# The first stage of a pre-norm attention and gated-MLP layer: slots of one chunk with fixed lags, and the even chunks normalised on GpSimd

### What does this kernel compute?

```python
def layernorm(x): return (x - mean(x)) / sqrt(var(x) + 1e-5)

def attn(h):                      # h: (2, 4096, 2048)
    qf, kf = h @ Wq.T, h @ Wk.T   # rank 64, the same for all 16 heads
    p = softmax(qf @ kf.T)
    v = h @ Wv.T
    return (p @ v) @ Wo.T

def ffn(h):
    g = silu(h @ W1.T) * (h @ W3.T)      # 8192 wide
    return walsh_hadamard(g) @ W2.T

x = x + attn(layernorm(x))
x = x + ffn(layernorm(x))
```

### Which lines change?

Each engine's program of the first stage is written as slots, one per chunk. ScalarE takes rstd for two chunks at a time (one Ln and one Exp on two columns), and in slot s copies out the transposes of chunk s-4 and, in every fourth slot, the qf/kf of group (s-10)/4. VectorE takes the statistics of chunk s and one row maximum of score s-11 in each slot, instead of four maxima in every fourth. TensorE's score matmuls of a group are spread behind the transposes of the next two groups. GpSimd normalises the even chunks 0 to 28, behind its issue of all the loads; VectorE normalises the last two chunks, 30 and 31. Odd chunks up to 29 stay on ScalarE. The arithmetic is the same.

```diff
@@ -121,6 +121,7 @@
         s_nmr = sem("s_nmr")
         s_nmD = sem("s_nmD")
         s_nmA = sem("s_nmA")
+        s_nmP = sem("s_nmP")
         s_T = sem("s_T")
         s_Te = sem("s_Te")
         s_K = sem("s_K")
@@ -185,6 +186,15 @@
             for jc in range(4, NJ):
                 load_x(jc)
 
+            def norm_pool(jc):
+                e.wait_ge(s_rs, 2 * (jc // 2) + 2)
+                yv = y_tok[:, :, jc, :]
+                e.tensor_scalar(yv, yv, mv[:, jc, 0:1], rstd[:, jc:jc + 1],
+                                ALU.subtract, ALU.mult).then_inc(s_nmP, 1)
+
+            for jc in range(0, NJ - 2, 2):
+                norm_pool(jc)
+
             def load_wv(i):
                 e.dma_start(out=wv_sb[i % 4].rearrange("p c q -> p (c q)"),
                             in_=wvH[i, :, :]).then_inc(s_wv[i % 4], 16)
@@ -280,11 +290,12 @@
                 e.wait_ge(s_out[k], 16 * 8)
 
         def act_program(e):
-            def rs(jc):
-                e.wait_ge(s_mv, jc + 1)
-                e.activation(lnv[:, jc:jc + 1], mv[:, jc, 1:2], AF.Ln, bias=eps_t[:, :]).then_inc(s_rs, 1)
-                e.wait_ge(s_rs, 2 * jc + 1)
-                e.activation(rstd[:, jc:jc + 1], lnv[:, jc:jc + 1], AF.Exp, scale=-0.5).then_inc(s_rs, 1)
+            def rs(b):
+                two = slice(2 * b, 2 * b + 2)
+                e.wait_ge(s_mv, 2 * b + 2)
+                e.activation(lnv[:, two], mv[:, two, 1], AF.Ln, bias=eps_t[:, :]).then_inc(s_rs, 1)
+                e.wait_ge(s_rs, 2 * b + 1)
+                e.activation(rstd[:, two], lnv[:, two], AF.Exp, scale=-0.5).then_inc(s_rs, 1)
 
             def norm_act(jc):
                 e.wait_ge(s_nmr, jc // 2 + 1)
@@ -309,18 +320,15 @@
                 e.copy(kf[0:64, g * 512:(g + 1) * 512], bank[4][64:128, :]).then_inc(s_kf, 1)
 
             e.wait_ge(s_cst, N_CST)
-            for jc in range(NJ):
-                rs(jc)
-                if jc >= 1 and (jc - 1) % 2 == 1:
-                    norm_act(jc - 1)
-                if jc >= 2:
-                    t_evict(jc - 2)
-                if jc % 4 == 2 and jc >= 4:
-                    kf_evict(jc // 4 - 1)
-            norm_act(NJ - 1)
-            t_evict(NJ - 2)
-            t_evict(NJ - 1)
-            kf_evict(NG - 1)
+            for slot in range(2, NJ + 7):
+                if slot % 2 == 0 and slot <= NJ:
+                    rs((slot - 2) // 2)
+                if slot % 2 == 1 and 3 <= slot < NJ:
+                    norm_act(slot - 2)
+                if 4 <= slot < NJ + 4:
+                    t_evict(slot - 4)
+                if slot % 4 == 2 and slot >= 10:
+                    kf_evict((slot - 10) // 4)
 
             for hf in range(2):
                 if hf == 1:
@@ -400,14 +408,15 @@
                 e.bn_aggr(mv[:, jc, :], bn[jc % 2][:, :, :]).then_inc(s_mv, 1)
 
             def norm(jc):
-                e.wait_ge(s_rs, 2 * jc + 2)
-                if jc % 2 == 0:
-                    yv = y_tok[:, :, jc, :]
-                    e.tensor_scalar(yv, yv, mv[:, jc, 0:1], rstd[:, jc:jc + 1],
-                                    ALU.subtract, ALU.mult).then_inc(s_nmD, 1)
-                else:
-                    e.scalar_tensor_tensor(nmr[:, jc:jc + 1], mv[:, jc, 0:1], -1.0,
-                                           rstd[:, jc:jc + 1], ALU.mult, ALU.mult).then_inc(s_nmr, 1)
+                e.wait_ge(s_rs, 2 * (jc // 2) + 2)
+                yv = y_tok[:, :, jc, :]
+                e.tensor_scalar(yv, yv, mv[:, jc, 0:1], rstd[:, jc:jc + 1],
+                                ALU.subtract, ALU.mult).then_inc(s_nmD, 1)
+
+            def neg_mean(jc):
+                e.wait_ge(s_rs, 2 * (jc // 2) + 2)
+                e.scalar_tensor_tensor(nmr[:, jc:jc + 1], mv[:, jc, 0:1], -1.0,
+                                       rstd[:, jc:jc + 1], ALU.mult, ALU.mult).then_inc(s_nmr, 1)
 
             def row_max(n, ic, g, b):
                 e.wait_ge(s_S, n + 1)
@@ -435,18 +444,18 @@
                 e.wait_ge(s_l, hf + 1)
                 e.reciprocal(linv[:, 4 * hf:4 * hf + 4], bank[4][:, 0:4]).then_inc(s_linv, 1)
 
-            for jc in range(NJ):
-                stats(jc)
-                if jc >= 1:
-                    norm(jc - 1)
-                if jc % 4 == 3 and jc >= 4:
-                    for ic in range(4):
-                        n = 4 * (jc // 4 - 1) + ic
-                        row_max(n, ic, jc // 4 - 1, 5 + n % 3)
-            norm(NJ - 1)
-            for ic in range(4):
-                n = 4 * (NG - 1) + ic
-                row_max(n, ic, NG - 1, 5 + n % 3)
+            for slot in range(NJ + 11):
+                if slot < NJ:
+                    stats(slot)
+                if slot % 2 == 0 and 2 <= slot < NJ:
+                    neg_mean(slot - 1)
+                if slot == NJ:
+                    norm(NJ - 2)
+                    norm(NJ - 1)
+                if slot >= 11:
+                    g, ic = divmod(slot - 11, 4)
+                    n = 4 * g + ic
+                    row_max(n, ic, g, 5 + n % 3)
             max_row(0, 4)
             for k in range(8):
                 for m in range(4 * k, 4 * k + 4):
@@ -502,8 +511,10 @@
                 return y_tok[:, dc // 4, jc, (dc % 4) * 128:(dc % 4 + 1) * 128]
 
             def transposes(jc):
-                if jc % 2 == 0:
-                    e.wait_ge(s_nmD, jc // 2 + 1)
+                if jc >= NJ - 2:
+                    e.wait_ge(s_nmD, jc - NJ + 3)
+                elif jc % 2 == 0:
+                    e.wait_ge(s_nmP, jc // 2 + 1)
                 else:
                     e.wait_ge(s_nmA, jc // 2 + 1)
                 for h in range(2):
@@ -529,13 +540,13 @@
                 e.matmul(bank[b], qf[0:64, ii * 128:(ii + 1) * 128], kf[0:64, j * 512:(j + 1) * 512],
                          start=True, stop=True).then_inc(s_S, 1)
 
-            def scores0(g):
-                e.wait_ge(s_kf, kf_count(g))
-                for ic in range(4):
-                    n = 4 * g + ic
-                    if n >= 3:
-                        e.wait_ge(s_rm, n - 2)
-                    score(n, ic, g, 5 + n % 3)
+            def score0(g, ic):
+                n = 4 * g + ic
+                if ic == 0:
+                    e.wait_ge(s_kf, kf_count(g))
+                if n >= 3:
+                    e.wait_ge(s_rm, n - 2)
+                score(n, ic, g, 5 + n % 3)
 
             def max_transpose(hf, b):
                 e.wait_ge(s_mb, 2 * hf + 2)
@@ -563,13 +574,21 @@
             e.wait_ge(s_idt, 48)
             for jc in range(NJ):
                 transposes(jc)
+                if jc % 4 == 0 and jc >= 8:
+                    score0(jc // 4 - 2, 0)
+                    score0(jc // 4 - 2, 1)
+                if jc % 4 == 1 and jc >= 8:
+                    score0(jc // 4 - 2, 2)
                 if jc % 4 == 1 and jc >= 4:
                     kq(jc // 4 - 1)
-                if jc % 4 == 2 and jc >= 4:
-                    scores0(jc // 4 - 1)
+                if jc % 4 == 2 and jc >= 8:
+                    score0(jc // 4 - 2, 3)
+            for ic in range(3):
+                score0(NG - 2, ic)
             kq(NG - 1)
-            scores0(NG - 1)
-            e.wait_ge(s_kf, kf_count(NG - 1))
+            score0(NG - 2, 3)
+            for ic in range(4):
+                score0(NG - 1, ic)
             max_transpose(0, 4)
 
             for hf in range(2):
```

### What did one profiled run look like?

How to read it: one execution, slowest core, us unless ns; L and a number is a source line. 1 busy time by engine, 2 the same in 40 slices (tenths; PEclk the granted TensorE clock), 3 DMA queues, 4 the chain that set the end, 5 groups by cost and what they waited for, 6 DMA issues and landing times.

```text
span 2100.7 us, 23477 instructions; the slowest of 8 cores (2095.0 to 2100.7 us)
## 1 busy us (share of the span) xinstructions
PE 1957.2 (93%) x9187; PEld 906.5 (43%) x9368; DVE 364.2 (17%) x523; ACT 402.2 (19%) x588; POOL 136.7 (7%) x249
## 2 busy tenths in 40 slices
PE   3555999999999999999999999999996999999999
PEld 2333444444444444444444444444442344444444
DVE  6663170500044101010010100100100000000000
ACT  4664303111111211111111111111111730000000
POOL 4000000000100000000000000000001001010100
PEclk8666999999999999999999999999998999999999
DMA  9920000845272688777777877877879238192740
GB/s 147 159 27 1 1 1 1 147 92 107 50 192 116 77 100 96 96 90 91 99 88 90 99 88 91 99 91 89 97 94 109 48 81 160 44 167 70 129 108 25
DMA packets 69865, 186.71 MB, mean 89 GB/s; under 512 B 7680, under 2 KB 24064, under 8 KB 67200
## 3 DMA queue, kind: packets, MB, share of 16 engines
q0 software_dynamic: 47568, 134.76, 42.3%
q1 hardware_dynamic: 17584, 42.05, 16.4%
q10 hardware_dynamic: 4608, 8.39, 1.1%
HBM read 286.36 MB, written 16.78 MB: 144 GB/s over the span
## 4 chain that ended last, share of the span: by engine, by line
PE 91%; DMA 3%; issue 2%; ACT 2%; DVE 2%; POOL 0%; DVEq 0%; ACTq 0%; SPq 0%; POOLq 0%
PE pp L720 21%; PE pp L685 21%; PE pp L676 21%; PE pp L601 8%; PE pp L654 5%; PE pp L630 5%; PE pp L591 3%; PE pp L524 2%; PE pp L696 1%; PE pp L665 1%; DMA arena<-xT 1%; PE pp L514 1%; DVE bn L398 1%; ACT arena L302 1%; ACT arena L292 1%
## 5 line engine op out<-in xcount | busy, mean ns | idle before, releaser
L676 PE MATMUL pp<-arena 128*128 128x512 bf16 x2007 | 460.0, 379 | 2.2
L685 PE MATMUL pp<-arena 128*128 128x512 bf16 x2007 | 460.0, 379 | 2.2
L720 PE MATMUL pp<-arena 128*128 128x512 bf16 x2007 | 450.9, 380 | 3.1 <-ACT arena L380 0.7
L720 PEld LDWEIGHTS pp<-arena 128*128 128x128 bf16 x2048 | 196.3, 98 | 252.5 <-issue 25.9
L685 PEld LDWEIGHTS pp<-arena 128*128 128x128 bf16 x2048 | 200.4, 98 | 241.6
L676 PEld LDWEIGHTS pp<-arena 128*128 128x128 bf16 x2048 | 200.3, 98 | 241.4
L492 DVE TENSOR_TENSOR arena<-arena,pp 128x512 bf16<-128x512 bf16 x128 | 88.0, 687 | 821.0 <-PE pp L685 808.1
L362 ACT ACTIVATE arena<-pp 128x512 bf16<-128x512 f32 x128 | 76.4, 597 | 764.0 <-PE pp L676 745.5
L601 PE MATMUL pp<-arena 128*128 128x512 bf16 x751 | 166.6, 379 | 1.0 <-issue 0.2
L514 PE MATMUL pp<-idt_t,arena 128*128 128x128 bf16 x512 | 52.5, 289 | 94.1 <-ACT arena L292 76.5
L601 PEld LDWEIGHTS pp<-arena 128*128 128x128 bf16 x768 | 74.5, 98 | 91.6 <-issue 3.4
(11 more groups left out here) (57 smaller groups left out, 759.4 us busy)
## 6 DMA issues: line engine op xcount, KB each, us to landing
arena<-w1H POOLq DMA_DIRECT2D x64, 512.0 KB, 5.6
arena<-w3H POOLq DMA_DIRECT2D x64, 512.0 KB, 5.6
arena<-w2H POOLq DMA_DIRECT2D x64, 512.0 KB, 7.4
arena<-xT POOLq DMA_DIRECT2D x32, 512.0 KB, 51.2
arena<-arena SPq DMA_DIRECT2D x128, 128.0 KB, 9.7
arena<-wvH POOLq DMA_DIRECT2D x16, 512.0 KB, 5.2
arena<-woH POOLq DMA_DIRECT2D x4, 2048.0 KB, 25.2
arena<-xT SPq DMA_DIRECT2D x8, 1024.0 KB, 5.9
```

The costliest lines, as they stand in the source:

```text
L676: mm = e.matmul(bank[u % 2], w1_sb[a % 4][:, c, :], y2[:, c, tt * 512:(tt + 1) * 512], start=(c == 0), stop=(c == 15))
L685: mm = e.matmul(bank[2 + u % 2], w3_sb[a % 4][:, c, :], y2[:, c, tt * 512:(tt + 1) * 512], start=(c == 0), stop=(c == 15))
L720: mm = e.matmul(bank[4 * (p % 2) + tc], hp[:, b, (4 * tg + tc) * 128:(4 * tg + tc + 1) * 128], w2_sb[q % 16][:, b % 4, :], start=(b == 0), ...
```

### How fast was the old version?

| | before |
|---|---|
| time, median of 3 runs | 2102.14 us (2101.77 to 2102.56) |
| profiled execution, its own time | 2102.24 us |
| its span on the slowest core | 2100.7 us (cores: 2095.0 to 2100.7) |
| TensorE busy / VectorE / ScalarE / GpSimd | 1957.2 / 364.2 / 402.2 / 136.7 us |
| mean granted TensorE clock | 0.964 of full speed |

### What was predicted before the run?

Without lockstep the fullest engine bounds the first stage: slot 6 at 35 us, 32 slots taking 122 us, 8 us for the last group, 165 us instead of 207.5. That gives 2063 us, 8 in 10 between 2050 and 2080.

### What happened to the run time?

Faster: a run takes 0.64% less time than it did.

Without the executions in which a whole die runs some per cent longer at a lower granted clock, the changed kernel takes 2088.0 us (median of eight runs, 2082.95 to 2097.05) beside 2101.8 us before on the same chip (seven runs, 2101.32 to 2102.56). The ratio is 0.9936, 95% interval 0.992 to 0.9953, a gain of 0.6%. The likeliest time given was 2063 us, the range 2050 to 2080 us; no run lies in it. The profiled execution took 2092.85 us; its slowest core spans 2091.3 us, the fastest 2075.0.

What follows compares the result with a forecast made beforehand.

Steps and rivals of the forecast that it cites:

- fixed lags: First stage: each wait becomes one for work several slots old, ending the lockstep of about 6.2 us a chunk.
- the fullest engine: First stage: VectorE about 3.5 us per chunk, ScalarE about 3.4, TensorE as much or a little more; 3.8 us taken.
- the forecast 165: End of first stage: second stage's first scores at 165 us instead of 207.5, a gain of 42 us.
- 3 us guessed for it: Start of first stage: GpSimd's normalisation of chunk 0, issued after its last load at 26.1 us, guessed at 3 us.
- 3.8 us a slot: First stage: pace claimed for each slot; the remaining 32 slots take 122 us, to 157 us.
- Each wait is for work several slots old: First stage: claim that the change removes the engines' lockstep, leaving only the fullest engine; 3.8 us a slot.
- The danger: First stage: GpSimd normalisation of 13 us or more ends the kernel at 2135 us; slower by over 0.2%, chance 0.06.
- break-even: First stage: GpSimd normalisation length at which the change neither gains nor loses, put near 10.5 us.
- slot 6: Start of first stage: slot put at 35 us, after ScalarE's first copy at about 31 us; 32 slots remain.
- a tail of 19 us: End of first stage, slow case: fifteen GpSimd normalisations end at 221 us, the tail at about 240 us.
- all later work is released by the first stage: After the first stage: the gain of 42 us stays, less a few for imperfect slots, giving 2063 us.

### Why the prediction missed

The main cause of the small gain is the move of the even chunks' normalisation to GpSimd. The slots alone, with the even chunks left on VectorE, take 2044.9 us, 2.7% less than the kernel before. With GpSimd's part added they take 2083 us in four runs and 2093 to 2097 us in four others; over the eight, all but 0.6% is given back. Added to the old programs without slots, GpSimd's part makes the kernel 0.3% slower (2108.5 us).

The prediction said that fixed lags take away the waits between the engines, and that the fullest engine is what remains, at 3.8 us a chunk. That was right of the slots. With the even chunks on VectorE the chain of waits runs on VectorE alone, 3.7 us a chunk, where the stage took 6.2 us before. The second stage's first scores then start near 148 us, not at the forecast 165; in part that is the start, since without GpSimd ScalarE's first copy comes at 23 us, where 31 was forecast. That the changed kernel is faster at all, as forecast, is owed to the slots.

The step that failed is the cost of the move. The prediction let one GpSimd normalisation delay the start, with 3 us guessed for it, and put nothing for it into the 3.8 us a slot. Three terms were wrong or missing:

- A normalisation of 128x2048 on GpSimd was guessed at 3 us; it takes 7.24 us. VectorE took 0.76 us for it. With it halved to 3.78 us (half of each chunk left unnormalised), and minus mean times rstd formed on ScalarE, the kernel takes 2050.3 us; with the whole one, 2073 us.
- VectorE's product of mean and rstd, 0.10 us, was not in the sum. While GpSimd normalises it stands until 4.66 us into that normalisation, up to 8.6 us behind two normalisations back to back, and ScalarE and the next rstd wait for it. With the product formed on ScalarE the kernel takes 2073 us (two runs), 10 us less than the 2083 us of the change on cores whose clock was undisturbed. The Trainium skill, "SBUF — State Buffer", section "Who interferes with whom", states that a VectorE instruction with two SBUF inputs contends with a GpSimd instruction that reads SBUF, and that one with at most one SBUF input, outside VectorE's 2-port modes, does not. The trace agrees: the product has two SBUF inputs, while the statistics, with one, take a mean of 675 ns in the changed kernel and 679 ns before. The same page of the Trainium skill, section "Terms", has the loser blocked for the full instruction; here it was released 4.66 us into 7.24, and the measurement decides.
- "Each wait is for work several slots old" was taken from the lags as written. Counted along one loop, only three slots lie between the transposes of a chunk and the row maximum of the score behind them, and VectorE takes that maximum before the statistics that release GpSimd's next normalisation. With GpSimd's 7.24 us in it this loop is the longest chain: 18.8 us per group of four chunks, 4.7 us a chunk instead of 3.8. With 0.8 us in their place it would take some 12.4 us (an estimate from these rows), less than the 14.8 us of VectorE's own work. With the product formed on ScalarE the group takes 17.6 us; taking the maxima two slots later, besides, shortened it to 16.0 us and the time from 2073 to 2067 us, while moving scores and maxima together left both as they were (17.6 us, 2071.8 us).

Of the 38 us between 2083 and 2044.9 us the product's wait so accounts for some 10 and half of the GpSimd normalisation's length for some 23. Open is the division of the last 5.4 us, between the kernel with halved GpSimd work and the one without GpSimd: the 3.78 us that are left, ScalarE's two small operations, and GpSimd's start behind the issue of all loads at 25.8 us are all in it.

The first scores started at 186 to 189 us instead of 165. The danger was named: GpSimd's unknown duration, with the kernel slower at 13 us or more and break-even near 10.5 us. From one normalisation to the next 9.4 us passed, by 7.24 us of work and some 2.1 us of wait, close to break-even. The range held none of this: a duration without a row was put in as a guess and given no width. Two sums of the prediction do not come out as written, and neither decides: ScalarE's first copy, which stands in slot 4, at 31 us and 3.8 us a slot put slot 6 at 38.6 us, not at 35, and break-even by its own terms (fifteen normalisations from 26 us and a tail of 19 us, against 207.5 us) is 10.8 us.

That all later work is released by the first stage, so that its gain stays, held where the clock was undisturbed: of some 18 us won at the first scores 19 us stayed in the runs of 2083 us, and with the slots without GpSimd 58 us at the first scores became 57 us of time. In the runs of 2093 to 2097 us some 10 us or more went again. In the one of them that was profiled, the cores that ended late had TensorE's granted clock at 0.81, with the engine busy throughout, until about 256 us. In its trace, eight matmuls of 512 columns took 2.27 us there and 1.89 us at full speed; 62 us at 0.81 are, by estimate, some 12 us of work lost. What puts some cores there was not tried and is open; in the profiles of the kernel before and of the six experiments the granted clock of every core is at half or at full speed throughout. Without this loss too, 2083 us lies outside the forecast range.

### What carries over to other kernels?

An engine that is idle is not a free engine: before moving work to it, put its own duration, not the old engine's, into every loop of waits that goes through it, and count the lag along each loop in slots, not program by program. When a duration has no row in the trace, the range has to span what the break-even says. And a change that does two things is best measured in halves: here one half was worth 2.7% and the other took most of it back.

### What did the runs show of the hardware?

- One tensor_scalar on GpSimd, 128x2048 bf16 with two per-partition operands, takes 7.23 to 7.25 us in every instance, and two back to back 14.46 us; half the columns take 3.78 us. The same operation on VectorE takes 0.76 us in the kernel before and 0.81 us in the slots without GpSimd.
- A VectorE operation on one number per partition can take 8.64 us when its two inputs lie in SBUF and GpSimd is normalising; with GpSimd idle it takes 0.10 us. Each time that it met a GpSimd normalisation it ended 4.66 us into one, not at its end.
- The upper level of TensorE's granted clock was 0.81 instead of 1.00 for some 160 us of one execution, on two neighbouring cores of each die and not on the other two; for the last 62 us of them the engine was busy without a pause, and the clock returned to 1.00 while it still was.
